# A graph kernel: the gather queue waits once for four ring places, and VectorE compares four tiles in one operation in the last two passes

## The edit

GpSimd's queue waits for the ring once for every four gathers, for the last of the four places, where it waited once for each. The semaphore increment that stands behind this wait is dropped with it for the other three. The first pass has the same, with its increment behind the wait for the staged indices kept. In the forward and backward pass VectorE makes the one-hots of four tiles by one tensor_tensor with both operands broadcast, in eight places instead of four; it makes those of a group before it adds the four products of the group before. TensorE waits once for four one-hots there.

```diff
@@ gathers
-                        pool.wait_ge(free, i * (SPAN // together) + base + u // together + 1)
-                        apart(pool, S["pool_waited"])
+                        if u % GROUP == 0:
+                            pool.wait_ge(free, i * (SPAN // together) + base + (u + GROUP) // together)
+                            apart(pool, S["pool_waited"])
                         pool.indirect_dma_start(out=gbuf[:, u % RING, 0:width], out_offset=None, in_=table,
@@ first_gathers
                     if r == 0:
                         pool.wait_ge(S["staged"], i * WIDE + v + 1)
+                        apart(pool, S["pool_waited"])
...
-                    if not first:
-                        pool.wait_ge(S["mm"], (i - 1) * LONG + u + 1 + 8)
-                    apart(pool, S["pool_waited"])
+                    if not first and u % GROUP == 0:
+                        pool.wait_ge(S["mm"], (i - 1) * LONG + (u + GROUP) + 8)
+                        apart(pool, S["pool_waited"])
@@ TensorE, scatter_pass
-                        pe.wait_ge(S["one_hot"], n + 1)
+                        if u % GROUP == 0:
+                            pe.wait_ge(S["one_hot"], n + GROUP)
...
-                        pe.matmul(bank[u % 4][:, 0:width], oh[:, u % 4, :], gbuf[:, u % RING, 0:width],
+                        pe.matmul(bank[u % 4][:, 0:width], oh[:, u % 8, :], gbuf[:, u % RING, 0:width],
                                   start=True, stop=True).then_inc(S["mm"], 1)
@@ VectorE, scatter_pass
+                def add(i, u):
+                    n = i * SPAN + T * k + u
+                    b = dve.snap(regs[u % RING], min_val=0, max_val=NB - 1)
+                    dve.wait_ge(S["mm"], n + 1 + 8)
+                    dve.wait_ge(S["accd"], n + 4)
+                    to = acc[:, ds(b, 1), lo:lo + width].rearrange("p a f -> p (a f)")
+                    dve.tensor_tensor(to, bank[u % 4][:, 0:width], to, ALU.add).then_inc(S["accd"], 1)
+
                 with dve.Fori(0, TURNS) as i:
-                    scatter_turn(i, k, loc, None, blk, lo, width, lambda i, u: None)
+                    for g in range(GROUPS + 1):
+                        if g < GROUPS:
+                            t = 4 * g
+                            dve.wait_ge(S["mm"], i * SPAN + T * k + t + 4)
+                            dve.tensor_tensor(oh[:, t % 8:t % 8 + 4, :], iota[:, :].unsqueeze(1).to_broadcast([P, GROUP, P]),
+                                              loc[:, ds(i * SPAN + t, GROUP)].unsqueeze(2).to_broadcast([P, GROUP, P]),
+                                              ALU.is_equal).then_inc(S["one_hot"], GROUP)
+                        if g:
+                            if g % 2:
+                                dve.load(regs, blk[0:1, ds(i * SPAN + 4 * (g - 1), RING)])
+                            for u in range(4 * g - 4, 4 * g):
+                                add(i, u)
```

## The computation

```python
def _gcn_layer(x, W, b, src, dst, norm, n_nodes):       # layer 0, used twice
    xt = x @ W
    msg = xt[src] * norm[:, None]
    agg = jax.ops.segment_sum(msg, dst, num_segments=n_nodes)
    return jax.nn.relu(agg + b)
...
# layer 2: gathered, added, silu, summed by row
h = jnp.concatenate([x[row], x[col]], axis=-1)
msgs = jax.nn.silu(h @ W1.T + b1) @ W2.T + b2
agg = jax.ops.segment_sum(msgs, row, num_segments=n_nodes)
...
# layer 3: two sums of half width (128)
mf = (x @ W_f.T)[row] * ew[:, None]
y_forward = jax.ops.segment_sum(mf, col, num_segments=n_nodes)
mb = (x @ W_b.T)[col] * ew[:, None]
y_backward = jax.ops.segment_sum(mb, row, num_segments=n_nodes)
...
x = _layernorm(x + _L3_gnn_ref(x, edge_index, ...), axis=-1)
```

## The kernel as it stood

| what | value |
|---|---|
| time, median of 3 | 8263.22 us (8261.49 to 8269.09) |
| the profiled execution's own time | 8263.45 us |
| span of the profile | 8261.7 us |
| GpSimd (POOL) busy | 4442.9 us, 54% |
| VectorE (DVE) busy | 5078.2 us, 61% |
| TensorE (PE) busy | 5796.1 us, 70% |

### Profiler output for the unedited kernel

The page is one execution under the profiler, slowest core; times in us unless marked ns, Lnnn a source line. Parts: engine busy times, 40 slices in busy tenths (PEclk is TensorE's granted clock), DMA queues, the critical chain, the costliest instruction groups (busy, mean ns, idle before and its releaser), DMA issues. The chain is left out here.

```text
span 8261.7 us, 146173 instructions
## 1 busy us (share of the span) xinstructions
PE 5796.1 (70%) x26732; PEld 3785.7 (46%) x26733; DVE 5078.2 (61%) x16930; ACT 1934.0 (23%) x3005; POOL 4442.9 (54%) x5024
## 2 busy tenths in 40 slices
PE   5566667899999766646899997972555555555550
PEld 4333334577777536534555554542333333333330
DVE  8878777477777349975777775556333333433335
ACT  4000000288888113311333332320000000000000
POOL 0477777377777200000777773000777777777770
PEclk7577778999999775558999998987555555555555
DMA  2244444333333100002333334001111114111122
GB/s 85 65 124 124 124 122 134 107 102 103 103 103 103 29 4 0 0 0 93 101 103 104 104 103 95 0 10 49 53 52 52 52 52 50 52 52 52 52 51 64
DMA packets 305932, 583.48 MB, mean 71 GB/s; under 512 B 88448, under 2 KB 175558, under 8 KB 305412
## 3 DMA queue, kind: packets, MB, share of 16 engines
q0 software_dynamic: 185408, 469.86, 21.5%
q1 hardware_dynamic: 120388, 112.31, 4.5%
HBM read 544.64 MB, written 43.61 MB: 71 GB/s over the span
## 5 line engine op out<-in xcount | busy, mean ns | idle before, releaser
L1551 DVE TENSOR_TENSOR acc<-bank,acc 128x256 f32 (+1 forms) x3552 | 1272.9, 358 | 1716.5 <-PE bank L729 1346.8
L729 PE MATMUL bank<-ring,oh 128*128 128x128 f32 x3552 | 1336.7, 485 | 933.8 <-issue 616.3
L729 PEld LDWEIGHTS bank<-ring,oh 128*128 128x128 f32 x3552 | 885.1, 312 | 1385.4 <-issue 973.6
L494 POOL CAST stage_i<-s_idx 128x8 int32 (+1 forms) x224 | 45.9, 205 | 1924.6 <-DMA q_table<-hq 1193.3
L509 POOL DMA_INDIRECT ring<-h_table,stage_i x888 | 856.3, 964 | 256.1 <-PE bank L802 150.8
L509 POOL DMA_INDIRECT ring<-q_table,stage_i x888 | 845.8, 953 | 262.2 <-issue 133.3
L509 POOL DMA_INDIRECT ring<-fwd_table,stage_i x888 | 846.2, 953 | 261.2 <-issue 208.0
L509 POOL DMA_INDIRECT ring<-bwd_table,stage_i x888 | 846.2, 953 | 258.7 <-issue 194.8
L1128 ACT ACTIVATE ring<-big 128x889 f16<-128x889 f16 x840 | 873.9, 1041 | 214.3 <-PE bank L813 181.6
L813 PE MATMUL bank<-ring,big 128*128 128x445 f16 (+1 forms) x3360 | 775.0, 353 | 0.0
L1562 DVE TENSOR_SCALAR oh<-iota,d_loc,d_norm 128x128 f32<-128x128 f32 x1776 | 649.2, 369 | 83.2 <-DVE big L1633 20.3
(11 more groups left out here) (384 smaller groups left out, 8624.9 us busy)
## 6 DMA issues: line engine op xcount, KB each, us to landing
big<-places_in_block SPq DMA_DIRECT2D x111, 256.0 KB, 3.5
ring<-h_table,stage_i POOLq DMA_INDIRECT x888, 2.8
ring<-q_table,stage_i POOLq DMA_INDIRECT x888, 2.7
ring<-fwd_table,stage_i POOLq DMA_INDIRECT x888, 2.5
ring<-bwd_table,stage_i POOLq DMA_INDIRECT x888, 2.5
big<-x_and_degree,stage_i POOLq DMA_INDIRECT x536, 2.8
h_table<-hq SPq DMA_DIRECT2D x50, 128.0 KB, 1.7
x_table<-big SPq DMA_DIRECT2D x1, 6400.0 KB, 20.3
```

Source lines behind the costliest of these rows:

```text
L729: pe.matmul(bank[u % 4][:, 0:width], oh[:, u % 4, :], gbuf[:, u % RING, 0:width], start=True, stop=True).then_inc(S["mm"], 1)
L1551: dve.tensor_tensor(to, bank[u % 4][:, 0:width], to, ALU.add).then_inc(S["accd"], 1)
```

## Expected

GpSimd's gather queue was taken to bound the four later passes. Waits and increments saving 0 us, the coarser wait costing 0 to 10 and the wide compare absorbed were summed to -5 to +10 us: 8262 us, range 8235 to 8285.

## Measured

New time over old: 1.0133, so slower.

The kernel after takes 8375.15 us (median; 8365.86 to 8381.09) against 8263.01 us: 1.3% slower, ratio 1.0133 with a 95% interval of 1.012 to 1.0147. The profiled span is 8367.2 us against 8261.7. It lies outside of the range that was forecast.

The account below looks back on a forecast made before the run.

Parts of the forecast that it names:

- what VectorE's new operation costs: Four compares become one operation of about 0.69 us; it delays a turn's first matmul by about 0.4 us, which the room takes.
- room there: VectorE and TensorE run behind GpSimd's gather queue, with room in the two last passes.
- the gap of 0.30 us belongs to the gather: Idle time before each gather is the instruction's own; dropping three of four waits and increments removes 0 us.
- The way that the prediction named as the strongest to the other side: Increments sit in the gap: 0.05 us for each of 666 gathers, five passes, 165 us less; faster by over 0.2%: 0.14.
- The 5 us of gain in its sum: Lower end of the summed effect on the kernel's time, given as -5 to +10 us.
- the coarser wait: A group's first gather needs the matmul five tiles back; only a rare late landing uses up the margin: 0 to 10 us.
- The margins of 2.7 and 3.0 us: Time in hand between the needed matmul or add and the gather: 3.0 us at a turn's end, 2.7 in layer 2.

## Review

### Why the prediction was wrong

**The main cause.** In the two last passes the time is set by GpSimd, which issues one gather after another. The change gave VectorE an operation of 0.68 us with both inputs in SBUF, once for four tiles, and a gather that started more than 0.04 us into it was held past its end. 266 of the 1776 gathers of these passes took 1.355 us on average instead of 0.944, and GpSimd's gather time there rose by 98.1 us, of a profiled loss of 105.5 (8261.7 to 8367.2 us). With the iota row read from PSUM instead, the operation just as long and everything else of the change in place, the longest gather took 978 ns and the kernel ran as before (8272.04 us beside 8274.13, ratio 0.9996, 0.9986 to 1.0006). With only VectorE's and TensorE's part of the change the kernel lost 98 us (8372.38 us, 1.2%), with only GpSimd's part some 12 us (8285.71 us); together that is 110 of the 112 us of the whole.

**How the hold works, as the traces show it.** An undisturbed gather takes 0.94 us. One that starts inside the operation, from 0.04 us after its start on, ends 0.82 us after the operation does. So it seems to need what VectorE holds only from about 0.12 us after its start, and the delay is the rest of VectorE's operation less 0.12 us. That explains why one wide operation is worse than four narrow ones, though VectorE is busy for less (0.68 us against four times 0.28): a single-tile compare of 0.28 us can hold a gather for 0.16 us at most by this, and the gathers of the kernel before took 953 ns on average and 1024 at most; those that such a compare held ended 0.82 us after it as well. Four such compares in a row, at the same place in the order, gave 950 ns and 8277.38 us (ratio 1.0003). The Trainium skill, "SBUF — State Buffer", section "SBUF: two separate sides", says that VectorE and GpSimd share one pair of SBUF ports, that an operation of VectorE with two SBUF inputs takes it against a GpSimd operation that reads SBUF, and that whoever comes second is blocked fully and not slowed. In one direction the trace agrees: a gather (which reads its row numbers from SBUF) that comes second ends at a fixed 0.82 us after the compare, and with one input from PSUM there was no hold. In the other direction it doesn't, and the measurement decides: the 149 compares that start while a gather runs take 0.69 us on average and 0.72 at most, though the gather still has 0.60 us to run on average. The port itself no run here shows. Nor is a second tensor input needed: a compare of one SBUF tensor with one SBUF number for each partition (0.48 us, first pass of the kernel before) holds gathers in the same way, to 1.09 us on average. So, in the operations of these traces that were compared, there is a hold where all inputs lie in SBUF, and none where one lies in PSUM.

**The step that failed: what VectorE's new operation costs.** The prediction priced it by its own length, 0.69 us (measured 0.68), and by what it delays on TensorE, found room there, and so put it at 0 us; with VectorE's and TensorE's part alone it cost 98. The length was right, and so was the room: with this part alone the gathers' idle time was 259.8 and 259.3 us in the two passes, against 261.2 and 258.7 before. But the prediction took the 0.95 us of a gather as fixed and never asked whether an operation on an engine with room can lengthen one on the engine that sets the time. The trace before had the answer in the second pass: there a gather that starts 0.31 us into an f16 multiplication with two SBUF inputs takes 1.19 us. The operation by which the compare was priced, an addition in layer 2 of the same width, reads one input from PSUM and holds no gather (16 start well inside one, and the longest takes 0.948 us); it was a good measure of the length and a misleading one of the effect.

**The step that held: the gap of 0.30 us belongs to the gather.** The prediction said that dropping waits and increments would save nothing, since earlier gathers with none between them stood 0.30 us apart as well. After the change three gathers of four have none, and the gap is still 0.30 us; with GpSimd's part of the change alone the kernel was not faster but 0.15% slower. The way that the prediction named as the strongest to the other side, increments that do sit in the gap, didn't come about. Its price was a slip too: 0.05 us for each of 666 gathers in five passes is 166.5 us, or 8097 us, where it wrote 165 and 8095. The 5 us of gain in its sum, and the 28 in its range, had no term of their own.

**The term that was sized about right: the coarser wait.** The prediction gave it 0 to 10 us, for a rare late landing. Alone it cost 0.15% (0.05 to 0.24%), some 12 us, just above that; the idle time before the gathers grew by 13.7 us. The margins of 2.7 and 3.0 us hold in the steady part. They are used up in the first 100 us of the second pass and at the end of layer 2 and of the forward pass. At the end of the forward pass of the kernel before the last landings that the trace holds come 4 to 12 us after their gather's start instead of the usual 2.5; there the gap before a gather is 1.8 to 1.9 us once per group with the coarser wait, and 0.6 to 1.0 us at each gather without.

**Why as much as 98 us.** A compare covers 0.68 us of the 5.0 us in which four gathers start, 1.25 us apart. With starts spread evenly, (0.68 - 0.12) / 1.25 = 45% of the compares would catch one, with a mean delay of 0.28 us: 444 × 0.45 × 0.28 = 56 us. 266 of 444 (60%) delayed one to over 1.1 us, by 0.41 us on average: 109 us, less at most 16 us that the single compares had cost before (953 ns on average against a median of 944, 1776 times). The starts aren't spread evenly: 219 of the 320 inside a compare fall in its first 0.16 us, where an even spread would put some 57 (444 × 0.16 / 1.25), and there most of the compare is still ahead. The compare follows an add, which follows a matmul, which follows a landing, so it can keep step with the gathers. That this chain is what makes the hits more frequent is argued, not shown.

### What to carry to other kernels

Where GpSimd issues the DMAs that set the time, read each new VectorE operation by where its inputs lie first and by its length second: one that reads only from SBUF can hold a gather for nearly its whole length, with VectorE itself far from full (441 us busy in 1120 of the forward pass before). Merging short operations into a long one makes the hold longer; keep them short, or take one input from PSUM: either way the gathers here were back at 949 to 950 ns. And before pricing an operation by a row of the same shape, check that its inputs lie in the same memories, and look in the trace at what the other engine's instructions lasted beside it.

### What the runs showed that was not expected

A gather issued by GpSimd can last 1.48 us instead of 0.94 because of VectorE, and the page shows this as busy time, not as a wait: no releaser names VectorE. Only the maximum beside an unchanged median (944, 944) gives it away. And a semaphore wait that is already satisfied, with an increment, costs nothing between two gathers: the gap is 0.30 us with them and without.
